# Cross-attention's square root between the context splits, and self-attention's head pairs written out

### Which function is being tuned?

```python
x = x + xattn(layernorm(x), ctx, mask)    # 8 x 224 x 1024, context 8 x 750 x 1024
x = x + ffn(layernorm(x), ...)

def xattn(h, mem, mask):                  # no projections
    scores = where(mask, h @ mem.T / sqrt(1024), -1e30)
    return softmax(scores) @ mem

def ffn(h, ln1_w, ln2_w, Wq, Wk, Wv, Wo, A, B, W_in, W_up, W_down):
    attn = causal_attention(rmsnorm(h, ln1_w), Wq, Wk, Wv, Wo)   # 16 heads of 64
    mod = 0.1 * tanh(attn @ A)
    g = rmsnorm(h, ln2_w)
    gate = silu(g @ W_in.T + mod * (g @ A) @ B)
    return h + (gate * (g @ W_up.T)) @ W_down.T
```

### What does the change do?

In cross-attention's odd steps ScalarE splits five of the eight chunks, takes the square root and copies the v projection, and then splits the other three; VectorE's low splits are ordered alike. In self-attention the Python loop writes out all eight pairs on every engine that uses `schedule`; the waits of the pairs from 2 on are then against constants. SyncE's and GpSimd's loops stay.

```diff
+        LATE = 5
...
                     elif at(1) is not None:
-                        first.split_high(act, t.batch + 1)
+                        first.split_high(act, t.batch + 1, range(LATE))
                 if tm1 is not None or at(2) is not None:
...
                                          ps_t[1][0:TS, 0, H * R:VW], ACT.Copy).then_inc(ha_ready, 1)
+                if odd and t1 is not None:
+                    first.split_high(act, t.batch + 1, range(LATE, DC))
             schedule(act, step)
...
                 if odd and t1 is not None:
-                    first.split_low(dve, t.batch + 1, range(DC // 2, DC))
+                    first.split_low(dve, t.batch + 1, range(DC // 2, LATE))
                 if tm2 is not None:
...
                                             vout[:, :, 0, :].bitcast(F32), ALU.subtract).then_inc(v_lo, 1)
+                if odd and t1 is not None:
+                    first.split_low(dve, t.batch + 1, range(LATE, DC))
...
-            for x in range(16):
-                run(0, 0, x, False)
-            for x in range(16):
-                run(1, 1, x, True)
-            with eng.Fori(2, HP - 1, 2) as pair:
+            for pair in range(HP):
                 for x in range(16):
-                    run(pair, 0, x, True)
-                for x in range(16):
-                    run(pair + 1, 1, x, True)
+                    run(pair, pair % 2, x, pair > 0)
             for x in range(UNITS + 3):
                 run(HP, 0, x, False)
```

### What did one profiled run look like?

How to read it: one execution, slowest core, us unless ns; L and a number is a source line. 1 busy time by engine, 2 the same in 40 slices (tenths; PEclk the granted TensorE clock), 3 DMA queues, 4 the chain that set the end, 5 groups by cost and what they waited for, 6 DMA issues and landing times.

```text
span 2721.8 us, 41863 instructions
## 1 busy us (share of the span) xinstructions
PE 2630.0 (97%) x13464; PEld 2324.9 (85%) x13464; DVE 1809.6 (66%) x3464; ACT 1050.0 (39%) x2037; POOL 665.3 (24%) x479
## 2 busy tenths in 40 slices
PE   6999997999999999999999999998999999999999
PEld 3888886898989888888888888887888888888887
DVE  4877764777767666656665666577666666666656
ACT  3556553666656532322232223223232223222321
POOL 0011102100000043232323232323333332323231
PEclk8999998999999899999999999999999999999999
DMA  7877769000000031121112111244112111211122
GB/s 246 252 237 244 234 219 317 31 23 25 24 25 23 10 125 67 48 70 55 63 47 70 58 60 47 70 151 164 63 56 70 48 62 55 70 48 63 54 70 78
DMA packets 90798, 254.53 MB, mean 94 GB/s; under 512 B 9334, under 2 KB 33878, under 8 KB 90686
## 3 DMA queue, kind: packets, MB, share of 16 engines
q1 hardware_dynamic: 85054, 227.44, 25.3%
q0 software_dynamic: 5632, 25.69, 2.7%
HBM read 218.98 MB, written 34.12 MB: 93 GB/s over the span
## 4 chain that ended last, share of the span: by engine, by line
PE 63%; DVE 1%; DMA 1%; issue 1%; ACT 0%; POOL 0%; SPq 0%; DVEq 0%; ACTq 0%
PE ps_d L1256 22%; PE ps_z L1234 10%; PE ps_y L1234 10%; PE ps_w L1234 10%; PE ps_x L1234 10%; DMA z_first<-zT_dram 1%; PE ps_w L1242 0%; PE ps_y L1242 0%; DMA w_raw<-in_w_in 0%; DVE w L1409 0%; DVE wd L1413 0%; PE ps_z L1212 0%; DMA wd_raw<-in_w_down 0%; PE ps_y L1212 0%; PE ps_x L1212 0%
## 5 line engine op out<-in xcount | busy, mean ns | idle before, releaser
L1256 PE MATMUL ps_d<-wd,hid 128*128 128x512 f32 x2688 | 619.3, 391 | 2.6 <-issue 2.6
L1256 PEld LDWEIGHTS ps_d<-wd,hid 128*128 128x128 f32 x2688 | 506.6, 189 | 108.4 <-issue 3.0
L1174 POOL TENSOR_TENSOR w_raw<-w_raw,ln 128x1024 f32<-128x1024 f32 x128 | 241.6, 1909 | 859.3 <-DMA w_raw<-in_w_up 516.2
L1452 DVE TENSOR_TENSOR out_acc<-ps_d,out_acc 128x512 f32<-128x512 f32 x448 | 308.6, 689 | 167.6 <-PE ps_d L1256 163.7
L1315 ACT ACTIVATE wd<-wd_raw 128x1024 fp32r<-128x1024 f32 x64 | 67.9, 1061 | 575.6 <-PE ps_d L1256 467.8
L1409 DVE TENSOR_TENSOR w<-w_raw,w 128x512 fp32r<-128x512 f32 x257 | 201.3, 784 | 16.5 <-ACT w L1310 16.5
L1310 ACT ACTIVATE w<-w_raw 128x512 fp32r<-128x512 f32 x257 | 157.0, 623 | 116.1 <-POOL w_raw L1174 90.6
L1328 ACT ACTIVATE gate<-gate 128x448 f32<-128x448 f32 x128 | 74.0, 578 | 268.6 <-DVE gate L1421 268.6
L686 POOL TENSOR_TENSOR w_raw<-w_raw,s_tmp 128x512 f32<-128x512 f32 x65 | 87.1, 1339 | 305.3 <-DVE w L1409 304.7
L431 PE MATMUL ps_s<-z_first 128*112 128x376 f32 x768 | 142.7, 342 | 5.6 <-DVE low L589 3.1
L461 PE MATMUL ps_r<-z_last,pT 128*112 128x512 f32 (+1 forms) x576 | 143.7, 409 | 1.8 <-DVE pT L575 1.8
(11 more groups left out here) (236 smaller groups left out, 5078.7 us busy)
## 6 DMA issues: line engine op xcount, KB each, us to landing
w_raw<-in_w_in SPq DMA_DIRECT2D x66, 512.0 KB, 4.2
w_raw<-in_w_up SPq DMA_DIRECT2D x64, 512.0 KB, 4.2
wd_raw<-in_w_down SPq DMA_DIRECT2D x64, 512.0 KB, 5.1
ctT_raw<-in_ctxT SPq DMA_DIRECT2D x64, 375.0 KB, 7.6
ctx_raw<-in_ctx SPq DMA_DIRECT2D x40, 512.0 KB, 8.0
zT_dram<-z_last POOLq DMA_DIRECT2D x16, 896.0 KB, 5.4
z_first<-zT_dram SPq DMA_DIRECT2D x16, 896.0 KB, 12.2
xa<-in_x SPq DMA_DIRECT2D x16, 448.0 KB, 8.4
```

Of the source, the lines that this page charges most:

```text
L1174: nc.gpsimd.tensor_tensor(raw[:, i], raw[:, i], keep["ln2"][:].unsqueeze(2).to_broadcast([P, DC, P]), ALU.mult).then_inc(weights.scaled, 1)
L1256: last = nc.tensor.matmul(ps_d[(2 * k + at) % 4][:], hid[:, g, u, j * P:(j + 1) * P], wd[:, g, v, h * 512:(h + 1) * 512], start=(g == 0 an ...
L1452: nc.vector.tensor_tensor(part, ps_d[(2 * k + at) % 4][:], part, ALU.add).then_inc(added, 1)
```

### How long did it take before?

| What | us |
|---|---|
| measured, median of 3 | 2709.93 (2709.82 to 2719.52) |
| the profiled execution's own time | 2723.59 |
| its span in the trace | 2721.8 |
| TensorE matmul busy | 2630.0 (97%) |
| VectorE busy | 1809.6 (66%) |
| ScalarE busy | 1050.0 (39%) |
| TensorE busy within 130 to 550 us (cross-attention, then self-attention's start) | 387.41 of 420 |
| TensorE busy within 559 to 905 us (self-attention's loop) | 334.47 of 346 |

### What was expected?

TensorE was taken to bound both stages. From 2709.9 us, 11 us in self-attention (2 x 6.8 less 2 x 1.3) and some 1 us in cross-attention were subtracted, giving 2698 us, range 2689 to 2707.

### Did it help?

New time over old: 0.992, so faster.

The changed kernel takes 2689.43 us (median of four runs, 2688.59 to 2692.65) against 2710.69 us before (2709.82 to 2719.52): 21.3 us less, ratio 0.992 with a 95% interval of 0.9905 to 0.9934, which is 18 to 26 us less. (With its fourth run the median of the kernel before is 2710.69 instead of 2709.93 us.) In a later comparison it was 2688.68 against 2707.62 us, ratio 0.9924 (0.9907 to 0.994).

A forecast was written before the change was run, and what follows sets the result against it.

The forecast's parts named there:

- the class that was given 0.42: Whole kernel: the outcome faster by over 0.5%, chance 0.42.
- The back edges: Self-attention's loop: two back edges cost TensorE 6.8 us each, refilling and lower clock included; writing out the pairs regains it.
- A pace of first-time code: Self-attention: the looped pair's faster pace may go when written out, losing 1.3 us for each of two pairs.
- the forecast 54.9 us per pair: Self-attention: time of a looped pair of 368 matmuls at 382 per 57 us, against 56.2 for first-time code.
- Cross-attention, "some 1 us": Cross-attention's seven odd tiles: earlier root, but late low splits still ahead of VectorE's reciprocal; some 1 us gained in all.
- the forecast 0 to 0.5: Cross-attention: gain in us expected per odd tile from the new split order.
- The other side, about 2727 us: Late splits delay the reciprocal 2.5 us on seven odd tiles and straight code stalls like the edges; slower by over 0.5%: 0.06.

### Why the prediction came true in direction, and where its sum missed

The prediction was 2698 us, 12 us less than before, in a range of 2689 to 2707; the measured 2689.43 us is 21.3 us less. It lies 0.4 us inside the range, which is luck: two terms of the sum were off, both to the same side. The measured 0.8% also fell in the class that was given 0.42, not in the likeliest one (within 0.5%, 0.52). The main cause of the gain is that TensorE no longer stands still at two places: at the loop's back edges, worth 13.3 us (with the loop alone put back the kernel took 2702.77 us), and once per odd tile of cross-attention, with the clock that fell behind those waits, worth 8.2 us (with the old split order alone put back it took 2697.60 us). Both sizes compare medians of different comparisons; against the kernel before that ran beside them, the written-out pairs alone gained 17.8 us and the new split order alone 12.6 us. So both places are shown, and their sizes are good to a few us.

- **The back edges: right.** The prediction priced them at 6.8 us each, 13.6 together, from the matmuls missing in a window. The quarters at the edges show 13.3 us above their neighbours, and the loop alone put back costs 13.3. That these two agree so well is luck: in the trace with the loop put back the edges' quarters are 12.8 us above their neighbours, and three pairs slowed by GpSimd add 3.4 us. About 4.1 us of the first edge is TensorE idle with nothing owed to it (pieces of 2.17 and 1.92 us), and the rest refilling and matmuls at a granted clock of 0.5 (678 to 684 us), that is 1.2 GHz. It is TensorE's own loop: with that alone kept the kernel took 2703.57 us, and with those of ScalarE and VectorE alone 2696.34. That a loop waits for counts in registers is not the cost: away from its edges and from GpSimd's multiplications the looped quarters take 3.44 to 3.60 us, the written-out ones of the changed kernel 3.43 to 3.62. The Trainium skill, page "Runtime: NRT & Kernel Launch", section "Instruction fetch mechanics", says that a taken branch to code outside the small window that the engine holds must fetch its target before going on; the trace agrees with it, with idle pieces of 2.2 and 1.9 us at the jump and no wait on "issue" in the written-out pairs, though no row shows the fetch itself.
- **"A pace of first-time code", 2.6 us to be lost: wrong.** The prediction compared a written-out or first-passage pair, at 373 matmuls in 57 us, with a looped one at 382, and put the difference down to code that runs for the first time. The changed kernel, all first-time code, runs its pairs in 55.5 us each, and the looped pair with the 382 matmuls took 55.6 us from its first scores to the next pair's: the windows cut the pairs at different places, and the forecast 54.9 us per pair was never there. The slower pairs were those in which VectorE's scaling of prob waited behind two multiplications of GpSimd that stood back to back: 3.80 us for two scalings that take 0.53 us otherwise. Forcing GpSimd's multiplications together in the changed kernel cost 7.9 us. The Trainium skill, page "SBUF — State Buffer", section "Who interferes with whom", says that a VectorE operation in a mode with two ports and a GpSimd operation exclude each other for a whole instruction; by the rows it fits, since the scalings took 1.88 and 1.99 us, each about as long as one multiplication, and ended 0.13 us behind GpSimd's pair (594.46 against 594.33 us).
- **Cross-attention, "some 1 us": the term that was mis-sized, by seven or more.** Undoing it costs 8.2 us, and its steps are 11.0 us shorter in the two traces. One part of the reasoning held: VectorE's three late low splits still stand ahead of the reciprocal, and in the tile that the prediction read (the wait of 1.84 us) it starts only 0.4 us earlier behind ve. With xn itself in 0.80 instead of 1.04 us that step gained 0.7 us, a little more than the forecast 0 to 0.5. But the prediction took this one tile for all, and its reciprocal had been the earliest of the six: in the other five it started 0.5 to 1.9 us earlier within the step than before, since the root no longer stands behind splits that wait for loads or buffers (1.72 and 1.01 us of idle ScalarE in the tile that ends at 281.75 us). So three of the six odd steps gained 0.6 to 0.7 us and three 1.1 to 1.9, 1.1 in the mean. The waits for xn, 12.5 us in six tiles, vanished, and 4.3 us of waits for a late low split took their place.
- **The clock behind the wait: left out of the cross-attention term.** The prediction took the clock into its price for the back edges and forgot it here. In four of the six odd tiles with a wait of 1.75 to 2.46 us the granted clock was at 0.50 just afterwards; behind one of them three us held 11 matmuls, and the next step took 23.3 instead of 21.7 us. That is 6.4 us in the trace, about as much as the 6.7 us by which the odd steps themselves got shorter. With the waits gone no step from 110 to 400 us shows a clock below 1.00.
- **The other side, about 2727 us: did not happen.** The late splits didn't push the reciprocal back, and written-out code did not stall.

The two traces differ by more than the medians, 34.6 us: 11.0 in cross-attention, 21.3 in self-attention, 4.2 behind it, less 1.9 ahead of the two stages and between them. That execution of the kernel before was 13 us above its median, with 7.6 us of collisions with GpSimd among it, which depend on when two weight blocks land. What made the 4.2 us behind self-attention's scores, which the change does not touch, stays open. So does how much of the measured gain is fewer collisions: the two profiles of the changed kernel had none and one such slow pair, that of the pairs alone one, those of kernels with a loop somewhere one to three, and that of the kernel before five.

### What carries over to other kernels?

Read a wait in all the tiles in which it occurs, not in one: the tile read here showed less to gain than most. Price a short wait on a busy TensorE with the clock behind it: look at the granted clock in the two or three us after the wait, not at the wait alone. A loop's back edge on the engine that bounds the stage costs 6 to 7 us here, and it is that engine's program that has to be written out, the others' only to avoid a smaller loss. When two stretches of like work run at different paces, look in the timeline for the instruction that got longer before naming a cause, and look at what GpSimd does at that moment.

### What did the runs show of the hardware that was not expected?

- TensorE's granted clock fell from 2.4 to 1.2 GHz right behind waits of about 2 us in an otherwise busy stretch, in four of six odd tiles of the kernel before. The length of the wait alone does not tell when: waits of 1.75 and 1.86 us were followed by a clock of 1.00 and one of 1.84 us by 0.50, and with only the pairs written out a wait of 2.27 us was followed by 1.00 and one of 1.82 us by 0.50.
- Back edges of different engines overlap almost wholly: all three looping cost 2702.77 us, TensorE alone 2703.57, ScalarE and VectorE alone 2696.34, none 2689.43.
- Two VectorE scalings of 112x112 and 112x224 elements took 3.80 us beside GpSimd's pair of multiplications (1.88 and 1.99 us, one multiplication each) and 0.53 us without; where GpSimd's second came 0.34 us after the end of its first, they took 1.37 us.
